# q and k in tiles of half-heads: rope in four operations per pair of tiles, and its tables made at the end of the first routing stage

## The chip, the cores and the metric

The kernel runs on one core of a Trainium2 chip, and the metric is its device time in microseconds. The core's engines run side by side, each its own list in order: PE multiplies matrices into PSUM, DVE and ACT work elementwise and can read PSUM, POOL works elementwise in SBUF and issues indirect DMAs, and SP does nothing but issue DMAs. They meet only at semaphores.

## What is computed

The input is a float32 tensor x of 2 x 2048 tokens of 256 features. Three sublayers are added to it: half of a mixture of experts, an attention, and the same half mixture again.

```
x = x + 0.5 * ffn(layernorm(x))      # top 2 of 8 experts, 640 slots each, 256 -> 1024 -> 256
x = x + attn(layernorm(x))           # 16 heads of 16, rope on positions 679 to 2047
x = x + 0.5 * ffn(layernorm(x))

rotate_half(v) = concat(-v[8:], v[:8])           # in each head
rope(v)        = v * cos + rotate_half(v) * sin  # for q and for k
```

So the first 8 numbers of a head become `x1*cos1 - x2*sin1` and the last 8 `x2*cos2 + x1*sin2`. The rows of cos and sin differ by position; the first 679 positions pass as they are (cos 1, sin 0).

## The kernel before

**Stages.** The program runs five stages one after the other, each a block of its own whose engines all leave it together: the first routing (`route(0)`, layer norm, choice of experts and indirect stores of rows to their slots), the first experts (`experts(0)`), `qkv`, `attention` with the second routing behind it, and the second experts. An engine that reaches the end of a block drains and then waits for the others.

**The qkv stage** works on eight chunks of 512 tokens. For chunk c:

- DVE takes layer-norm statistics of chunk c+2 (`stats`) and normalises chunk c+1 (`norm_apply`, L365, four operations of 256 elements).
- PE transposes the normalised chunk (`norm_turn`, L374), ACT copies the result to SBUF (`norm_evacuate`, L379).
- PE makes four tiles f = 0 to 3 (L1039) of 128 features by 512 tokens: q of heads 0 to 7, q of heads 8 to 15, and the same for k. A float32 product counts as two matmuls in the trace, so a tile has four. Two PSUM banks (`pQ`) take turns. Between them PE makes v (L1050).
- DVE applies the bias and rope to a tile (L1130 and L1133). A tile holds in partitions 0 to 63 the first halves of its heads and in 64 to 127 the second halves. One operation over 128 partitions makes `(q+bias)*cos` in `ta`; two operations over 64 partitions each make `(q+bias)*sin` in `tb`, read from the other half of the tile.
- POOL adds the two (L1087) into `tr`, ACT rounds it to the high part (L1071), POOL subtracts for the low part (L1091), SP stores both parts to `qk_parts` in DRAM (L1013).

**The order in each engine's list for one chunk** is written out by hand. DVE: rope f0, rope f1, `norm_apply` of c+1, v of the first half, rope f2, v of the second half, statistics of c+2, rope f3. PE: f0, f1, v, f2, v, transposes of c+1, f3. ACT: high part of f0, f1, f2, then the copy of the transposed chunk c+1, then the high part of f3. POOL: the two small operations of the layer norm of c+1, then for each tile its addition and the low part of the tile two before it.

**After the sixth chunk** SP waits until its parts are stored and then loads the first head pair (`load_parts`, L960 to L963) in front of the stores of the last two chunks. PE and DVE do 16 tiles of the row maxima of that pair at the end of the stage (L970 into `pQ`, L1163), and the attention stage goes on with them.

**The tables** `cosT` and `sinT` (128 partitions by 2048 positions) are made at the end of `experts(0)` in eight groups: DVE spreads four position tiles (L298), PE transposes (L307), ACT copies (L314). At the end of that stage SP also loads the weights of experts 0 and 1 for the second experts.

**In attention** SP loads the second head pair, makes eight small stores of slot data (L1244), and sends the first row maxima on (L1235), for which the first scores (L1295) wait. From there on each unit is paced by DVE's maxima (L1376).

## Time and profile before

| | |
|---|---|
| device time, median of 3 runs | 2362.2 us (2358.91 to 2364.97) |
| the profiled execution | 2359.29 us, span 2357.2 us |
| PE busy | 2089.3 us, 89% |
| DVE busy | 1963.9 us, 83% |
| ACT busy | 1319.9 us, 56% |
| POOL busy | 549.1 us, 23% |
| first routing, first experts | 0 to 126.5, 126.6 to 391.8 |
| qkv | 391.9 to 557.4 |
| attention to the end | 557.4 to 2357.2 |

Busy shares are means over stages that have different limits: what a change inside one stage is worth has to be read from the order of events in that stage. The time outside the span is 2.1 us. A row of the timeline merges neighbouring instructions of one kind, and its second number is how long the merged group took from first start to last end.

### The profile page before, as it was taken

How to read it: one execution, taken by the hardware profiler on the slowest of the kernel's cores; microseconds unless marked ns; L12 is line 12 of the kernel's file. 1: busy time of each engine (PE TensorE's matmuls, PEld its weight loads, DVE VectorE, ACT ScalarE, POOL GpSimd, SP SyncE). 2: the span in 40 equal slices, each digit the busy share in tenths (PEclk: the TensorE clock that was granted, in tenths of full speed). 3: DMA queues.
4: the chain of work that ended last, by engine and by line, in shares of the span. 5: the costliest groups of instructions: out<-in, count | busy, mean ns of one | idle time of the engine just before them, and what ended most of it. 6: DMA issues, size and time to landing. Idle time of an engine off the chain costs nothing. (4 is left out here: it accounts for less than half of the span.)

```text
span 2357.2 us, 41886 instructions
## 1 busy us (share of the span) xinstructions
PE 2089.3 (89%) x16849; PEld 1170.8 (50%) x16849; DVE 1963.9 (83%) x3742; ACT 1319.9 (56%) x1445; POOL 549.1 (23%) x596
## 2 busy tenths in 40 slices
PE   4379997777999999999999999999999995639998
PEld 3369995443333333333333333333333334539998
DVE  5557775988899999999999999999999925747775
ACT  2223332210577777777777777777777781223332
POOL 5745553662000000000000000000000002645554
PEclk9999997985799999999999999999999997769999
DMA  7624455232000100000000010000001013524443
GB/s 251 220 65 121 121 127 154 107 134 99 2 30 13 38 32 9 36 33 20 23 33 29 14 37 33 8 36 33 21 23 35 13 42 110 174 71 101 114 112 61
DMA packets 99299, 161.01 MB, mean 68 GB/s; under 512 B 15524, under 2 KB 70116, under 8 KB 95972
## 3 DMA queue, kind: packets, MB, share of 16 engines
q1 hardware_dynamic: 78980, 124.35, 15.6%
q0 software_dynamic: 17664, 27.41, 6.0%
q10 hardware_dynamic: 2464, 6.60, 0.7%
q8 instruction: 133, 2.18, 0.4%
q14 instruction: 58, 0.48, 0.1%
HBM read 94.15 MB, written 67.85 MB: 69 GB/s over the span
## 5 line engine op out<-in xcount | busy, mean ns | idle before, releaser
L1376 DVE TENSOR_REDUCE mx<-pM 128x1 f32<-128x512 f32 x2032 | 1274.8, 684 | 37.9 <-PE pM L970 37.2
L1363 ACT ACTIVATE pt<-pS 128x1024 f32<-128x1024 f32 x1024 | 1049.3, 1025 | 323.7 <-PE pS L1295 317.0
L1311 PE MATMUL pOv<-pt,vh 128*32 128x256 f32 x8192 | 656.7, 392 | 15.8 <-ACT oe L1353 12.9
L970 PE MATMUL pM<-hk,hq 48*128 48x512 f32 x2032 | 589.6, 509 | 11.9 <-DVE mx L1376 3.4
L970 PEld LDWEIGHTS pM<-hk,hq 48*128 48x128 f32 x2032 | 237.5, 187 | 462.0 <-DVE mx L1376 440.4
L1295 PE MATMUL pS<-hq,hk 50*128 50x512 f32 x2048 | 459.3, 403 | 0.0
L1311 PEld LDWEIGHTS pOv<-pt,vh 128*32 128x32 f32 x8192 | 162.4, 108 | 390.7 <-issue 209.8
L1431 POOL CAST mp<-mx 128x16 fp32r<-128x16 f32 x32 | 6.3, 196 | 1289.9 <-DVE mx L1384 1289.9
L854 ACT ACTIVATE hfe<-pHe,b1ce 128x640 f32<-128x640 f32 x128 | 101.9, 796 | 266.4 <-issue 194.1
L1295 PEld LDWEIGHTS pS<-hq,hk 50*128 50x128 f32 x2048 | 223.9, 188 | 16.9 <-issue 16.5
L577 POOL DMA_INDIRECT slots<-rowsr,destr x128 | 127.4, 996 | 50.1 <-issue 37.3
L379 ACT ACTIVATE xTr<-pTr 128x1024 f32<-128x1024 f32 x16 | 16.4, 1024 | 152.8 <-PE pTr L374 152.8
L897 DVE TENSOR_TENSOR ybe<-pOe,B 128x256 f32<-128x256 f32 x80 | 33.8, 422 | 79.7 <-PE pOe L818 79.7
L818 PE MATMUL pOe<-W2se0hi,hide0hi 128*128 128x256 f32 x320 | 91.9, 287 | 0.5 <-DVE hide0lo L889 0.5
L818 PE MATMUL pOe<-W2se1hi,hide1hi 128*128 128x256 f32 x320 | 91.9, 287 | 0.4 <-DVE hide1lo L889 0.4
L818 PE MATMUL pOe<-W2se0hi,hide0lo 128*128 128x256 f32 x320 | 90.5, 283 | 0.0
L818 PE MATMUL pOe<-W2se1hi,hide1lo 128*128 128x256 f32 x320 | 90.5, 283 | 0.0
L818 PE MATMUL pOe<-W2se0lo,hide0hi 128*128 128x256 f32 x320 | 90.5, 283 | 0.0
L818 PE MATMUL pOe<-W2se1lo,hide1hi 128*128 128x256 f32 x320 | 90.5, 283 | 0.0
L1039 PE MATMUL pQ<-xTq,wqk 128*128 128x512 f32 x128 | 72.4, 707 | 19.9 <-ACT xTq L379 19.9
L943 POOL DMA_INDIRECT resid<-Ye,XEe x40 | 71.7, 1792 | 66.2 <-issue 45.5
L943 POOL DMA_INDIRECT out<-Ye,XEe x40 | 71.6, 1789 | 66.4 <-issue 45.0
(159 smaller groups left out, 2705.1 us busy)
## 6 DMA issues: line engine op xcount, KB each, us to landing
W<-L_ffn_w SPq DMA_DIRECT2D x32, 1024.0 KB, 8.0
qk_parts<-spl SPq DMA_DIRECT2D x32, 512.0 KB, 2.8
XEe<-slots SPq DMA_DIRECT2D x16, 645.0 KB, 4.3
hq<-qk_parts SPq DMA_DIRECT2D x32, 256.0 KB
hk<-qk_parts SPq DMA_DIRECT2D x32, 256.0 KB
attn<-oe SPq DMA_DIRECT2D x64, 128.0 KB
slots<-empty ACTq DMA_DIRECT2D x8, 645.0 KB, 10.8
XR<-L_attn_x SPq DMA_DIRECT2D x8, 512.0 KB, 5.3
```

Of the source, the lines that this page charges most:

```text
L379: nc.scalar.activation(nb.xT[q][:], nb.pT[:], ACT.Copy).then_inc(nb.xT_ready, 1)
L577: nc.gpsimd.indirect_dma_start(out=slots, out_offset=bass.IndirectOffsetOnAxis(ap=dest[q][:, k, j:j + 1], axis=0), in_=rows[q][:, k, j, :] ...
L818: ins = nc.tensor.matmul(pO[:, (SLOT_TILES * q + j) % 2, 0:D], hid[b][:, f, j * P:(j + 1) * P], W2s[a][:, f, :], start=(f == 0 and n == 0) ...
L854: nc.scalar.activation(hf[f % HRING][:].rearrange("p (h c) -> p h c", h=2), pH[:, f % 2, :, 0:HH], ACT.Gelu, bias=b1c[q][:, f:f + 1]).then ...
L897: nc.vector.tensor_tensor(out=y[:], in0=pO[:, (SLOT_TILES * q + j) % 2, 0:D], in1=B2[q][:], op=ALU.add).then_inc(o_out, 1)
L943: nc.gpsimd.indirect_dma_start(out=resid[m], out_offset=bass.IndirectOffsetOnAxis(ap=XE[q][:].bitcast(I32)[:, j, D + 1:D + 2], axis=0), in ...
L970: return nc.tensor.matmul(bank, q[r:r + QROWS, t * P:(t + 1) * P], k[r:r + QROWS, j * CHUNK:(j + 1) * CHUNK], start=True, stop=True)
L1039: ins = nc.tensor.matmul(pQ[:, f % 2, :], wqk[:, k, f * P:(f + 1) * P], nb.xT[q][:, k, :], start=(k == 0), stop=(k == KD - 1))
L1295: ins = nc.tensor.matmul(pS[:, g, e, :], hk[r // 2][SIDE * e:SIDE * e + MROWS, u * P:(u + 1) * P], hq[r // 2][SIDE * e:SIDE * e + MROWS, c ...
L1311: ins = nc.tensor.matmul(pO[32 * j:32 * (j + 1), cols], vh[r // 2][:, u, e, :], pt[u % RING][:, g, e, cols], start=(u == 0 and part == 0), ...
L1363: nc.scalar.activation(pt[u % RING][:, g], pS[:, g], ACT.Exp, scale=DH ** -0.5).then_inc(exped, 1)
L1376: nc.vector.tensor_reduce(out=mx4[q][:, s:s + 1], in_=pM[:, bank[s], :], axis=AX.X, op=ALU.max).then_inc(m_reduced, 1)
```

## The change

The tiles are cut the other way: f = 0 is the first halves of q of all 16 heads, f = 1 the second halves of q, f = 2 and 3 the same for k. Rope then works on a pair of tiles with four operations over all 128 partitions, two per tile. It starts when both tiles of the pair are made; `pQ` has four banks in place of two, and `ta` and `tb` hold pairs. The sine and cosine rows now differ for first and second halves, so there are four tables in one tile `big`, made in 16 groups at the end of `route(0)`, where their loads and POOL's two memsets move too. To make room, `big` is also the four buffers of the exponentials in attention, two of the four store buffers of qkv lie in the second expert's weight tile, whose load moves from the end of `experts(0)` to the beginning of attention, and the sums of the second routing lie in the tile of v, so that SP waits there until v has been read. The biases are loaded in four DMAs in place of eight, and three loops of SP are unrolled. The lists of ACT, the place of `norm_apply` on DVE, and the place of the transposes on PE stay as they were.

```diff
-            for f in range(FT):
-                for s in range(2):
-                    src = b_qkv[0, f * P:(f + 1) * P].rearrange("(h s d) -> s h d", h=HT, s=2)[s]
-                    sp.dma_start(bqk[s * 64:(s + 1) * 64, f:f + 1], src).then_inc(small_loaded, 16)
+            for f in range(FT):
+                w, s = f // 2, f % 2
+                src = b_qkv[0, w * D:(w + 1) * D].rearrange("(h s d) -> s h d", h=H, s=2)[s]
+                sp.dma_start(bqk[:, f:f + 1], src).then_inc(small_loaded, 16)
```

The tables, in the new function `rope_tables`; its parts for DVE, PE and ACT stand at the end of those engines' lists in `route(0)`:

```diff
+            SOURCES = ((0, 0, 1.0), (0, 1, 1.0), (1, 0, -1.0), (1, 1, 1.0))
+            GROUPS = len(SOURCES) * KT // 4
+                for g in range(GROUPS):
+                    n, s, sign = SOURCES[g // 4]
+                    t0 = 4 * (g % 4)
+                    if g >= 2:
+                        dve.wait_ge(wide_turned, g - 1)
+                    src = tab[:, n, t0:t0 + 4, s * HALF:(s + 1) * HALF].unsqueeze(2).to_broadcast([P, 4, H, HALF])
+                    dst = wide[:, g % 2].rearrange("p t (h d) -> p t h d", h=H)
+                    nc.vector.tensor_scalar(dst, src, sign, None, ALU.mult).then_inc(wide_made, 1)
```

The end of SP's list in `experts(0)`:

```diff
-                        for q in range(2):
-                            sp.wait_ge(o_out, SLOT_TILES * (NE - 1 + q))
-                            load_weights(sp, q, q)
+                        sp.wait_ge(o_out, SLOT_TILES * (NE - 1))
+                        load_weights(sp, 0, 0)
```

In qkv, the buffers and PE's list:

```diff
-                pQ = ps(scope, "pQ", [P, 2, CHUNK])
+                spl = [sb(scope, f"spl{r}", [P, PARTS, CHUNK], F32R)[:] for r in range(2)]
+                spl += [W1[1][:, r].rearrange("p (a t) -> p a t", a=PARTS).bitcast(F32R) for r in range(2)]
+                pQ = ps(scope, "pQ", [P, FT, CHUNK])
                                 if f == 3 and not (last and q):
                                     turn(c + 1, 1 - q)
-                                wait(pe, q_read, FT * c + f - 1)
+                                if f % 2 == 0:
+                                    wait(pe, q_read, FT * (c - 1) + f + 2)
```

Rope on DVE:

```diff
-                        dve.wait_ge(q_made, n + 1)
-                        wait(dve, summed, n - 1)
-                        nc.vector.scalar_tensor_tensor(out=ta[k % 2][:], in0=pQ[:, f % 2, :], scalar=bqk[:, f:f + 1], in1=cs,
-                                                       op0=ALU.add, op1=ALU.mult)
-                        for a, b in ((0, 64), (64, 0)):
-                            ins = nc.vector.scalar_tensor_tensor(out=tb[k % 2][a:a + 64, :], in0=pQ[b:b + 64, f % 2, :],
-                                                                 scalar=bqk[b:b + 64, f:f + 1], in1=sn[b:b + 64, :],
-                                                                 op0=ALU.add, op1=ALU.mult)
-                        ins.then_inc(q_read, 1)
+                        dve.wait_ge(q_made, n + 2)
+                        wait(dve, summed, n - 2)
+                        for s in range(2):
+                            own, other = f + s, f + 1 - s
+                            nc.vector.scalar_tensor_tensor(out=ta[p][:, s], in0=pQ[:, own, :], scalar=bqk[:, own:own + 1],
+                                                           in1=big[:, s, at], op0=ALU.add, op1=ALU.mult)
+                            nc.vector.scalar_tensor_tensor(out=tb[p][:, s], in0=pQ[:, other, :], scalar=bqk[:, other:other + 1],
+                                                           in1=big[:, 2 + s, at], op0=ALU.add, op1=ALU.mult).then_inc(q_read, 1)
-                            rope(n, k, 2 * (i % 2) + q)
+                            if f % 2 == 0:
+                                rope(n, k, 2 * (i % 2) + q)
                             if f == 1 and more:
                                 norm_apply(dve, nb, c + 1, 1 - q)
```

In attention:

```diff
-                pt = [sb(scope, f"pt{r}", [P, 2, 2, CHUNK]) for r in range(RING)]
+                pt = [big[:, r].rearrange("p (g e t) -> p g e t", g=2, e=2) for r in range(RING)]
                             load_parts(sp, 1, hq[1], hk[1], hd_loaded[1])
+                            load_weights(sp, 1, 1)
...
+                    sp.wait_ge(v_ready, PAIRS)
                     for q in range(2):
                         load_sums(sp, 0, q, num, rcp, o_loaded)
```

## Rows read from the trace of the kernel before

**Rows 1.** The qkv stage: length, busy us (count) by engine, PE clock, DMA share, GB/s.

```profile
404.00:557.40 153.40, 115.37 (x328) 61.96 (x328) 125.50 (x204) 26.61 (x41) 87.75 (x77) 0.84 0.36 130
```

**Rows 2.** Timeline of DVE in qkv: start, duration, instruction, count, idle before with releaser.

```profile
412.70 2.43 DVE L365 TENSOR_SCALAR xnq<-XR,mvq,rsq 128x256 f32<-128x256 f32 x4
...
474.69 0.75 DVE L1130 SCALAR_TENSOR_TENSOR ta<-pQ,bqk,cosT 128x512 f32<-128x512 f32 x1 [1.66 <-PE pQ L1039]
...
479.32 3.28 DVE L365 TENSOR_SCALAR xnq<-XR,mvq,rsq 128x256 f32<-128x256 f32 x4
...
483.87 1.51 DVE L1133 SCALAR_TENSOR_TENSOR tb<-pQ,bqk,sinT 64x512 f32<-64x512 f32 x2
...
487.87 0.72 DVE L1130 SCALAR_TENSOR_TENSOR ta<-pQ,bqk,cosT 128x512 f32<-128x512 f32 x1
...
491.77 0.75 DVE L1130 SCALAR_TENSOR_TENSOR ta<-pQ,bqk,cosT 128x512 f32<-128x512 f32 x1 [1.65 <-PE pQ L1039]
```

**Rows 3.** Timeline of PE in qkv, the same columns.

```profile
404.11 6.25 PE L1039 MATMUL pQ<-xTq,wqk 128*128 128x512 f32 x8 [1.11 <-ACT xTq L379]
...
482.66 1.09 PE L374 MATMUL pTq<-ident,xnq 128*128 128x128 f32 x8 [1.11 <-DVE xnq L365]
483.58 1.88 PE L1039 MATMUL pQ<-xTq,wqk 128*128 128x512 f32 x4
488.36 5.09 PE L1039 MATMUL pQ<-xTq,wqk 128*128 128x512 f32 x8 [2.89 <-ACT xTq L379]
...
522.51 6.78 PE L1039 MATMUL pQ<-xTq,wqk 128*128 128x512 f32 x8 [2.89 <-ACT xTq L379]
```

**Rows 4.** Timelines of POOL (three rows) and ACT (two rows) in the same chunk.

```profile
479.52 1.34 POOL L1087 TENSOR_TENSOR tr<-ta,tb 128x512 f32<-128x512 f32 x1
480.82 1.31 POOL L1091 TENSOR_TENSOR spl<-tr,spl 128x512 fp32r<-128x512 f32 x1
485.47 1.26 POOL L1087 TENSOR_TENSOR tr<-ta,tb 128x512 f32<-128x512 f32 x1 [3.34 <-DVE tb L1133]
...
486.76 0.63 ACT L1071 ACTIVATE spl<-tr 128x512 fp32r<-128x512 f32 x1 [5.25 <-POOL tr L1087]
487.30 1.01 ACT L379 ACTIVATE xTq<-pTq 128x1024 f32<-128x1024 f32 x1
```

**Rows 5.** Timelines of POOL, SP and PE where the first head pair is loaded.

```profile
514.96 1.31 POOL L1091 TENSOR_TENSOR spl<-tr,spl 128x512 fp32r<-128x512 f32 x1
...
519.36 0.78 SPq L960 DMA_DIRECT2D hq<-qk_parts  x1
...
543.69 0.80 PE L970 MATMUL pQ<-hk,hq 48*128 48x512 f32 x2 [7.52 <-DMA hk<-qk_parts]
```

**Rows 6.** End of experts(0): last indirect DMA, its landing, the landing before, POOL's drain.

```profile
380.55 1.56 POOL L943 DMA_INDIRECT resid<-Ye,XEe  x1 [1.32 <-DVE Ye L900]
...
DMA to landing us min/median/max: 7.6/7.6/7.6
...
DMA to landing us min/median/max: 3.8/3.8/3.8
...
L728 POOLq DRAIN  x2: 3309/3309/3309, 388.3 to 2353.6; - x2
```

**Rows 7.** End of route(0): POOL's drain and DVE's last row; table transposes later.

```profile
L400 POOLq DRAIN  x2: 5277/5288/5299, 121.1 to 2090.4; - x2
...
103.00 0.17 DVE L685 TENSOR_TENSOR rowsr<-gater,gsumr 128x8 f32<-128x8 f32 x1
...
381.76 4.24 PE L307 MATMUL pOe<-ident,wide 128*128 128x128 f32 x20 [0.39 <-DVE wide L298]
```

**Rows 8.** Timeline of SP at the beginning of attention, and PE's first scores.

```profile
569.25 20.63 SPq L1244 DMA_DIRECT2D slots<-meta  x7
592.87 1.43 SPq L1235 DMA_DIRECT2D hq<-mt  x2
...
598.94 1.11 PE L1295 MATMUL pS<-hq,hk 50*128 50x512 f32 x2
```

More of the change, by code:

```diff
@@ L306, in tensor @@
                     for j in range(4):
-                        last = nc.tensor.transpose(prep.banks[g % 2][:, j * P:(j + 1) * P], wide[:, g % 2, j, :], ident[:])
+                        last = nc.tensor.transpose(bank[:, g % 2, j * P:(j + 1) * P], wide[:, g % 2, j, :], ident[:])
                     last.then_inc(wide_turned, 1)
             def scalar(act):
-                for g in range(8):
+                for g in range(GROUPS):
                     act.wait_ge(wide_turned, g + 1)
-                    dst = (cosT, sinT)[g // 4][:, (g % 4) * CHUNK:(g % 4 + 1) * CHUNK]
-                    nc.scalar.activation(dst, prep.banks[g % 2], ACT.Copy).then_inc(tab_written, 1)
@@ L315, in scalar @@
-                act.wait_ge(tab_written, 8)
-            prep.sync, prep.gpsimd, prep.vector, prep.tensor, prep.scalar = sync, gpsimd, vector, tensor, scalar
+                    dst = big[:, g // 4, (g % 4) * CHUNK:(g % 4 + 1) * CHUNK]
+                    nc.scalar.activation(dst, bank[:, g % 2, :], ACT.Copy).then_inc(tab_written, 1)
+                act.wait_ge(tab_written, GROUPS)
+            tables.sync, tables.gpsimd, tables.vector, tables.tensor, tables.scalar = sync, gpsimd, vector, tensor, scalar
@@ L457, in _ @@
                                 load(2 * i + q, q, i)
+                        tables.sync(sp)
                         quarter = N // 4
@@ L544, in _ @@
                     pair_loop(pe, None, head, body, NCH // 2)
+                    if not project:
+                        tables.tensor(pe)
                 @block.scalar
@@ L568, in _ @@
                     pair_loop(act, None, head, body, NCH // 2)
+                    if not project:
+                        tables.scalar(act)
                 @block.gpsimd
@@ L591, in head @@
                         norm_rstd(pool, nb, 1, 1)
+                        if not project:
+                            tables.gpsimd(pool)
                         pool.wait_ge(slots_ready, 16 * NE * (m + 1))
@@ L723, in _ @@
                     pair_loop(dve, steps, head, body, NCH // 2)
+                    if not project:
+                        tables.vector(dve)
         def experts(m):
@@ L751, in experts @@
                 block = scope.enter_context(nc.Block())
-                if prep:
-                    prep.banks = [pO[:, g, :] for g in range(2)]
                 GROUPS = [(0, 2), (2, 4), (4, 5)]
@@ L1001, in _ @@
                         load(q, q, 0)
-                    with sp.Fori(1, NCH // 2) as i:
+                    for i in range(1, NCH // 2):
                         for q in range(2):
@@ L1010, in store @@
                             b, qc = i // 2, 2 * (i % 2) + q
-                            base = (b * FT + f) * PARTS * P
-                            dst = qk_parts[bass.ds(base, PARTS * P), bass.ds(qc * CHUNK, CHUNK)].rearrange("(a p) t -> p a t", a=PARTS)
-                            sp.dma_start(dst, spl[k % RING][:].bitcast(F32)).then_inc(stored[k % RING], 16)
-                    with sp.Fori(0, NCH // 2 - 1) as i:
+                            parts = qk_parts.rearrange("(b w a s p) t -> b w s p a t", b=B, w=2, a=PARTS, s=2)
+                            dst = parts[b, f // 2, f % 2, :, :, qc * CHUNK:(qc + 1) * CHUNK]
+                            sp.dma_start(dst, spl[k % RING].bitcast(F32)).then_inc(stored[k % RING], 16)
+                    for i in range(NCH // 2 - 1):
                         store(i, 0, ITEMS)
@@ L1086, in add @@
                         wait(pool, low, n - RING + 1)
-                        nc.gpsimd.tensor_tensor(out=tr[k % RING][:], in0=ta[k % 2][:], in1=tb[k % 2][:], op=ALU.add).then_inc(summed, 1)
+                        p, s = (k // 2) % 2, k % 2
+                        nc.gpsimd.tensor_tensor(out=tr[k % RING][:], in0=ta[p][:, s], in1=tb[p][:, s], op=ALU.add).then_inc(summed, 1)
                     def lowest(n, r):
```

98 lines of the change are left out of this document (45 added, 53 removed).

## The prediction, made before the changed kernel ran

> **What bounds the kernel now.** I read the busy times by stage first, then the timelines of single engines in qkv, then the ends of the blocks. Attention is paced by DVE's maxima, and nothing in it is changed but addresses and one load, so the change lives in qkv and at the seams around it. In qkv DVE is busy 125.50 of 153.40 us [rows 1], which looks like the bound. The timelines say more. A steady chunk takes 491.77 - 474.69 = 17.08 us, and of these DVE waits 1.66 us for PE's tile [rows 2]. So DVE's own work is 15.4 us, and the rest is a chain from DVE through POOL, ACT and PE back to DVE. That chain has to be followed, since the change makes DVE's part shorter and the chain's steps coarser. The stage does not end with DVE either: PE starts the maxima when the first head pair has landed, at 543.69 after 7.52 us of waiting [rows 5]. That load is issued when the parts of the sixth chunk are stored. So what counts is when the sixth chunk is through.
>
> **Rope itself.** Two operations over 64 partitions take 1.51 us, and one over 128 takes 0.75 [rows 2]: the price is per operation. A pair of tiles now takes 4 x 0.755 = 3.02 us in place of 6 x 0.755 = 4.53. That is 3.02 us per chunk and 24.2 us over eight chunks, if DVE's list set the pace.
>
> **What the pairing adds.** Call R0 and R1 the rope of the q pair and of the k pair. R1 may start only when tile f3 is made. On PE f3 stands behind the transposes of the next chunk, and these wait for `norm_apply`, which on DVE stands right behind R0. Before, rope f2, both v copies and the statistics lay between `norm_apply` and rope f3 and covered this. Now only one v copy does. In the same way R0 of the next chunk needs two tiles from PE, before one. ACT's copy of the transposed chunk still stands behind the high part of f2, which needs the first half of R1. So every step of a chunk is in one ring, and its length is a sum. With t the start of R1:
>
> 1. Two operations of R1: 1.51 us. From the end of such an operation, 483.87 + 1.51 = 485.38, through POOL's addition at 485.47, ACT's rounding at 486.76 and its copy at 487.30 to PE's start at 488.36 are 2.98 us [rows 2 to 4]. PE starts f0 at t + 4.49.
> 2. PE makes f0 and f1, eight matmuls. At the upper clock that is 2 x 1.88 = 3.76 us; after 2.89 us of idleness it took 5.09 in one chunk and 6.78 in another [rows 3]. PE will now have been idle 4.5 us each time (from just before t to t + 4.49). I take the middle of the last two, 5.9; the bounds are 3.76 and 6.78. DVE is free by then: v and statistics took 487.87 - 485.38 = 2.5 us [rows 2], so it waits from about t + 5.5.
> 3. R0: 3.02 us.
> 4. `norm_apply`. Its four operations took 2.43 us where POOL added one tile beside them and 3.28 where POOL ran two and the end of a third; they ended 482.60 - 482.13 = 0.47 us after POOL's last [rows 2, 4]. After R0 POOL has the addition of f0, begun 1.42 us before R0's end, the low part of f2, the addition of f1 and the low part of f3. The first takes 1.26 us, as the addition that ran alone, the others 1.30 each, as from 479.52 to 480.82 [rows 4]; they end 5.16 - 1.42 = 3.7 us after R0, and `norm_apply` 0.47 later: 4.2 us, bounds 2.4 and 4.3.
> 5. Transposes and f3: from 482.60 to 483.58 + 1.88 = 485.46 are 2.86 us [rows 3].
>
> The ring is 4.49 + 5.9 + 3.02 + 4.2 + 2.86 = 20.5 us against 17.08 before. The work taken from DVE becomes waiting and 3.4 us more are added.
>
> On step 4 the Trainium skill agrees with the rows: "GPSIMD Engine Reference", section Key points, says that GpSimd shares its SBUF interfaces with VectorE and contends with some of its operations.
>
> **The end of experts(0).** DVE, PE and ACT lose the table work there, but they were not last. POOL's last indirect DMA, issued at 380.55, took 7.6 us to land where the one before took 3.8, and then POOL drained for 3.31 us from 388.3 [rows 6]. The weights of expert 1 were loading beside it. That load is gone, so the landing should take 3.8 again: -3.8 us, bounds -4.5 and 0.
>
> **From there to the load.** Chunk 0: PE starts at 404.11 - 3.8 = 400.3, makes both tiles in 6.25 [rows 3], R0 ends at 409.6, `norm_apply` has one addition beside it (2.43 [rows 2]), transposes and f3 take 2.86: R1 starts at 414.9. Five rings later it starts for the sixth chunk at 517.4. The low part of that chunk's f3 is made behind R0 of the seventh: 4.49 + 5.9 + 3.02 + 3.7 = 17.1 later, 534.5. Before, that low part ended at 514.96 + 1.31 = 516.27 and the load began 3.09 us later [rows 5]. So the load begins at 537.6 against 519.36: +18.3 us. Written with the ring P, it begins at 414.65 + 6P, and the change is even at P = 17.45. The load itself keeps its 24.3 us, and R1 of the last chunk, which has no `norm_apply` in front, is done some 3 us before it lands. Attention starts 18.3 us later.
>
> **The tables in route(0).** DVE is done at 103.2 there, and the block stays open until 121.1 + 5.28 = 126.4 for POOL's scatters and drain [rows 7]. Sixteen groups of four transposes at 4.24 / 20 = 0.21 us are 13.6 us, with 1.5 for the first spread and the last copy, which ends near 118.3. The cover is 8 us; the cost is 0 unless they run 60% slower. POOL's memsets lie where it waits for statistics. Should DVE's 16 operations slow POOL's scatters as they slow its additions (0.05 us each, 1.31 against 1.26 [rows 4]), that is 0.8 us at most. I take 0. The four bias DMAs less and the table loads leave SP where nobody waits: 0.
>
> **The weights in attention.** Three DMAs now stand on SP between `load_parts` and the eight small stores, behind which the first row maxima are sent. SP was done with the stores at 589.88 and waited for the maxima until 592.87, 3.0 us [rows 8]. Three issues cost some 1.5 us, and the scores began at 598.94 with PE kept busy by maxima until then. I take 0, bounds 0 and +6. The wait for v in front of the sums, the new place of the exponentials and the unrolled loops: 0; by the code POOL has copied the last of v a unit earlier.
>
> **Sum.** 2359.3 + 18.3 = 2377.6 against the profiled execution, which lies 2.9 below the median of the runs; for the median I say 2380.5. About 0.3% (7 us) is what a measurement can tell from no change.
>
> **The rivals.**
>
> *A warm ring.* PE is back at the upper clock when f0 begins: step 2 is 3.76, P = 18.4, the load begins at 525.1, +5.7 us, 2368. For it: the mean clock of the stage was 0.84 [rows 1], so PE is at the upper level most of the time. Against it: after a shorter idleness, 2.89 us, the two tiles took 5.09 or 6.78 us [rows 3].
>
> *A cold ring.* PE is at 1.2 GHz in step 2 and in step 5 as well: 6.78, and there half of 6.78 in place of 1.88 and 0.9 more for the transposes, P = 23.8, +38 us, 2400. For it: 4.5 us of idleness before f0 and some 1.6 before the transposes. Against it: before the transposes PE has just done 20 matmuls in a row, and now its transposes ran at the upper clock behind 1.11 us of idleness [rows 3].
>
> *DVE's list sets the pace,* the other side. If f3 did not wait for `norm_apply`, the ring would be 15.4 - 3.0 + 0.9 = 13.3 us, the load would begin 6 x 3.8 + 3.8 = 27 us earlier, 2335. It decides from a ring below 17.45. For it: DVE is the busiest engine of a chunk. Against it: the lists as quoted. The rule for this side is in the Trainium skill, "VectorE: DVE Perf Modes", section Rules for kernel authors: for chained operations reduce the number of operations. By it alone the whole 24 us come back.
>
> *The row maxima come late in attention.* SP took 20.63 us for seven of its small stores [rows 8], so it is held up there behind the load of the head pair. If 2 MB of weights in front of them add a third of that, 7 + 1.5 - 3.0 = 5.5 us come on top: 2386.
>
> **How the numbers follow.** Forecast (ring 19.6 to 21.4) 0.48, warm 0.15, cold 0.14, DVE's pace 0.10, late maxima 0.10, anything else 0.03. The warm case and what is left of the bounds (a shorter `norm_apply` among them) are 0.14 within 0.3%. The DVE case is 0.10 faster. The rest, 0.76, is slower. The range 2364 to 2398 takes in the warm case with the experts' gain at its best and nearly all of the cold one; the DVE case and the edge are left out.
>
> **What would show it.** Right: rope in 64 + 64 operations of 0.75 us, DVE idle some 5 us before R0 and some 2.2 before R1 of each chunk, both behind PE's `pQ`; chunks of 20 us; first head pair loaded near 538; POOL's last DMA of experts(0) landing in 4 us; the first block no longer than before. Wrong: chunks of 17 us or less, a clock above 0.84 in qkv, `norm_apply` under 3 us, or the first scores more than 42 us behind the start of attention.

## The result, and the profile of the changed kernel

| | before | after |
|---|---|---|
| median (lowest to highest), 4 runs each | 2360.55 us (2358.31 to 2364.97) | 2383.89 us (2380.24 to 2386.63) |
| profiled execution, its span | 2359.3, 2357.2 us | 2382.18, 2380.3 us |
| start of attention (first maxima of its own block) | 557.4 | 574.55 |
| first scores | 598.94 | 619.17 |

The ratio is 1.0096 with a 95% interval of 1.0077 to 1.0115: the change makes the kernel 23 us slower. The forecast was 2380.5 us, slower.

The stage first, with the columns of [rows 1], from the first f0 to the start of attention, and beside it the end of route(0):

```profile
401.30:574.50 173.20, 121.13 (x328) 64.24 (x328) 100.87 (x172) 26.55 (x39) 88.22 (x76) 0.82 0.31 115
...
115.78 1.19 ACT L292 ACTIVATE big<-pTr 128x512 f32<-128x512 f32 x2 [0.21 <-PE pTr L285]
```

The stage is 19.8 us longer (173.20 against 153.40), and DVE is busy 100.87 us in it in place of 125.50, 24.6 us less. Added up one by one, the rope operations fell from 71.7 to 47.6 us, by 24.1, as "Rope itself" says (24.2). The near equality with 24.6 is chance: `norm_apply` rose from 24.0 to 27.8 us, and operations that overlap, as below, count once in DVE's busy time. What was saved went into waiting. The last table copy ends at 116.97, inside route(0).

A chunk on DVE, where [rows 2] showed 17.08 us from one f0 to the next (columns: start, duration, instruction, count, idle before with its releaser):

```profile
485.53 0.75 DVE L1146 SCALAR_TENSOR_TENSOR ta<-pQ,bqk,big 128x512 f32<-128x512 f32 x1 [5.46 <-PE pQ L1052]
486.20 0.74 DVE L1148 SCALAR_TENSOR_TENSOR tb<-pQ,bqk,big 128x512 f32<-128x512 f32 x1
486.86 0.74 DVE L1146 SCALAR_TENSOR_TENSOR ta<-pQ,bqk,big 128x512 f32<-128x512 f32 x1
487.51 0.74 DVE L1148 SCALAR_TENSOR_TENSOR tb<-pQ,bqk,big 128x512 f32<-128x512 f32 x1
488.17 4.23 DVE L378 TENSOR_SCALAR xnq<-XR,mvq,rsq 128x256 f32<-128x256 f32 x4
...
495.31 0.75 DVE L1146 SCALAR_TENSOR_TENSOR ta<-pQ,bqk,big 128x512 f32<-128x512 f32 x1 [2.31 <-PE pQ L1052]
495.97 0.74 DVE L1148 SCALAR_TENSOR_TENSOR tb<-pQ,bqk,big 128x512 f32<-128x512 f32 x1
...
505.97 0.75 DVE L1146 SCALAR_TENSOR_TENSOR ta<-pQ,bqk,big 128x512 f32<-128x512 f32 x1 [5.51 <-PE pQ L1052]
```

R0 and R1 are the rope of the q pair and of the k pair, as in the prediction. R0 starts at 485.53 and again at 505.97: 20.44 us. Over the steady part of the stage its starts lie at 444.54, 464.99, 485.53, 505.97, 526.44 and 546.90, so the ring is 20.47 us on average. DVE waits 5.46 us before R0 and 2.31 before R1, both for PE's `pQ`. The same chunk on PE, ACT and POOL, where [rows 3, 4] showed the kernel before:

```profile
492.45 1.09 PE L387 MATMUL pTq<-ident,xnq 128*128 128x128 f32 x8 [1.79 <-DVE xnq L378]
493.38 1.88 PE L1052 MATMUL pQ<-xTq,wqk 128*128 128x512 f32 x4
499.69 6.25 PE L1052 MATMUL pQ<-xTq,wqk 128*128 128x512 f32 x8 [4.42 <-ACT xTq L392]
...
498.09 0.63 ACT L1084 ACTIVATE W<-tr 128x512 fp32r<-128x512 f32 x1 [6.45 <-POOL tr L1101]
498.63 1.01 ACT L392 ACTIVATE xTq<-pTq 128x1024 f32<-128x1024 f32 x1
...
488.25 1.46 POOL L1105 TENSOR_TENSOR W<-tr,W 128x512 fp32r<-128x512 f32 x1
489.67 1.31 POOL L1101 TENSOR_TENSOR tr<-ta,tb 128x512 f32<-128x512 f32 x1
490.94 1.31 POOL L1105 TENSOR_TENSOR W<-tr,W 128x512 fp32r<-128x512 f32 x1
496.79 1.26 POOL L1101 TENSOR_TENSOR tr<-ta,tb 128x512 f32<-128x512 f32 x1 [4.55 <-DVE tb L1148]
```

The ring can be walked here: R1 starts at 495.31, its second operation lets POOL add at 496.79, ACT rounds at 498.09 and copies at 498.63, PE starts f0 at 499.69 after 4.42 us of idleness and needs 6.25 us for two tiles, DVE's R0 starts at 505.97.

The end of experts(0), with [rows 6] for before (POOL's last indirect DMA, its landing, and the first memset of qkv behind it):

```profile
381.38 1.56 POOL L956 DMA_INDIRECT resid<-Ye,XEe  x1 [1.32 <-DVE Ye L915]
...
DMA to landing us min/median/max: 3.7/3.7/3.7
...
388.84 1.80 POOL L1117 MEMSET hk<- 32x2048 f32 x1 [5.91 <-POOLq L751]
```

From the last issue to the next block it is 388.84 - 381.38 = 7.46 us; before it was 11.3.

The beginning of attention, with [rows 8] for before:

```profile
585.51 0.46 SPq L170 DMA_DIRECT2D W<-L_ffn_w  x1
...
587.13 20.16 SPq L172 DMA_DIRECT2D B<-L_ffn_b  x1
607.33 8.81 SPq L1259 DMA_DIRECT2D slots<-meta  x8
616.18 1.46 SPq L1249 DMA_DIRECT2D hq<-mt  x2
...
619.17 0.79 PE L1311 MATMUL pS<-hq,hk 50*128 50x512 f32 x2 [2.43 <-DMA hq<-mt]
...
626.06 0.63 PE L1311 MATMUL pS<-hq,hk 50*128 50x512 f32 x2
...
628.22 0.63 PE L1311 MATMUL pS<-hq,hk 50*128 50x512 f32 x2
...
645.21 0.40 PE L1311 MATMUL pS<-hq,hk 50*128 50x512 f32 x2
...
647.73 0.40 PE L1311 MATMUL pS<-hq,hk 50*128 50x512 f32 x2
```

SP issues the three weight DMAs at 585.51 to 587.13 and is then held for 20.16 us at the third. The eight small stores follow, and the first row maxima leave at 616.18, at once behind them. The scores start at 619.17, 44.6 us behind the start of attention (41.5 before), and PE has waited 2.43 us for them. From then on a half unit (scores, sums and two maxima) takes 2.16 us (626.06 to 628.22) at the lower clock, and 1.26 us from 645.21 on (647.73 is two half units later). Before, the upper clock came at 614.5.

The sum of the profiled executions: the start of attention is 17.1 us later, the first scores 3.1 us more, and the lower clock holds on 10.4 us longer behind them, which costs 10.4 x (1 - 1.26 / 2.16) = 4.3 us. That makes 24.6; the sends of the maxima of the steady units are in fact all 24.2 to 24.5 us later (748.16 against 723.69). Behind attention 1.3 us come back. The spans differ by 23.1.

### The profile page after: what moved, and what is told of

It is laid out like the page before. It is cut to its first block and busy times, and to the rows that moved or that the text cites. A ratio compares the mean times of both kernels' runs of the same rounds, so it can differ in the third digit from the quotient of the medians.

```text
span 2380.3 us, 41805 instructions
## 1 busy us (share of the span) xinstructions
PE 2103.3 (88%) x16881; PEld 1176.9 (49%) x16881; DVE 1942.3 (82%) x3710; ACT 1324.9 (56%) x1453; POOL 549.0 (23%) x596
## 3 DMA queue, kind: packets, MB, share of 16 engines
q1 hardware_dynamic: 78980, 124.35, 15.7%
## 5 line engine op out<-in xcount | busy, mean ns | idle before, releaser
L1379 ACT ACTIVATE big<-pS 128x1024 f32<-128x1024 f32 x1024 | 1049.6, 1025 | 330.7 <-PE pS L1311 324.9
L1327 PE MATMUL pOv<-big,vh 128*32 128x256 f32 x8192 | 658.9, 393 | 15.9 <-ACT oe L1369 13.0
L1327 PEld LDWEIGHTS pOv<-big,vh 128*32 128x32 f32 x8192 | 162.5, 108 | 391.7 <-issue 212.2
L1311 PEld LDWEIGHTS pS<-hq,hk 50*128 50x128 f32 x2048 | 224.7, 188 | 19.9 <-issue 19.4
L1052 PE MATMUL pQ<-xTq,wqk 128*128 128x512 f32 x128 | 78.0, 755 | 32.1 <-ACT xTq L392 32.1
```

Source lines behind the costliest of these rows:

```text
L1052: ins = nc.tensor.matmul(pQ[:, f, :], wqk[:, k, f * P:(f + 1) * P], nb.xT[q][:, k, :], start=(k == 0), stop=(k == KD - 1))
L1311: ins = nc.tensor.matmul(pS[:, g, e, :], hk[r // 2][SIDE * e:SIDE * e + MROWS, u * P:(u + 1) * P], hq[r // 2][SIDE * e:SIDE * e + MROWS, c ...
L1327: ins = nc.tensor.matmul(pO[32 * j:32 * (j + 1), cols], vh[r // 2][:, u, e, :], pt[u % RING][:, g, e, cols], start=(u == 0 and part == 0), ...
L1379: nc.scalar.activation(pt[u % RING][:, g], pS[:, g], ACT.Exp, scale=DH ** -0.5).then_inc(exped, 1)
```

## The experiments

All are edits of the kernel before or of the changed one, in qkv or at its seams. A chunk below is the mean distance of ACT's copies of the transposes (from the third to the eighth; the first two rings are shorter), and "load" is the first DMA of the first head pair, at 519.36 before and 536.07 after.

| run | from | chunk, us: expected, measured | load at | median us (runs) | ratio to before, 95% |
|---|---|---|---|---|---|
| before | | 17.0 | 519.36 | 2360.55 (4) | 1 |
| after | | 20.5, 20.3 | 536.07 | 2383.89 (4) | 1.0096 (1.0077 to 1.0115) |
| e1 weights late | after | none stated, 20.4 | 538.28 | 2382.44 (6) | 1.0070 (1.0045 to 1.0095) |
| e2 copy first | after | 14.9, 17.5 | 519.51 | 2372.27 (10) | 1.0038 (1.0020 to 1.0057) |
| e3 busy PE | after | 18.0, 27.0 | 578.85 | 2435.62 (4) | 1.0284 (1.0247 to 1.0321) |
| e4 weights moved | before | none stated, 17.1 | 516.66 | 2365.62 (12) | 1.0010 (0.9988 to 1.0032) |
| e5 split wait | after | 18.6, 18.9 | 527.20 | 2377.80 (8) | 1.0068 (1.0040 to 1.0095) |
| e6 norm first | after | 18.5, 17.8 | 523.76 | 2371.59 (8) | 1.0056 (1.0029 to 1.0083) |
| e7 both first | after | 13, 14.7 | 508.09 | 2357.11 (10) | 0.9982 (0.9960 to 1.0004) |
| e8 both first | before | 14 to 15.4, 18.5 | 528.49 | 2368.87 (10) | 1.0053 (1.0033 to 1.0074) |
| e9 busy PE, short | after | 17.9, 17.9 | 524.14 | 2366.36 (1) | single run |
| e10 one rotation | before | 15.0, 14.9 | 504.99 | 2352.54 (8) | 0.9954 (0.9933 to 0.9975) |
| e11 opened | after | 13.3, 13.4 | 498.27 | 2339.61 (4) | 0.9877 (0.9837 to 0.9917) |
| e12 opened | before | 16.3 to 17.3, 15.4 | 512.30 | 2357.50 (10) | 0.9975 (0.9949 to 1.0001) |

The ratios are to runs of the kernel before in the same session. The changed kernel ran in the first session only, and the kernel before had medians of 2358.8 to 2368.0 us in the later ones, so a difference of medians to the changed kernel is good to some 10 us. One kernel's times scatter by 6 to 23 us within a session and follow the mean clock (the kernel before: 2354.4 us at 0.952, 2377.0 at 0.942). So a mechanism is read from the traces below, and the medians only bound it.

**Is it the clock?** e3 and e9 keep PE busy in the gap ahead of f0.

```
+    if not (isinstance(i, int) and i == 0 and q == 0):
+        wait(pe, q_read, FT * (c - 1) + 2)
+        for d in range(16):        # e9: range(5)
+            nc.tensor.matmul(pQ[:, 0, :], wqk[:, 0, 0:P], nb.xT[1 - q][:, 0, :], start=True, stop=True)
     pe.wait_ge(nb.xT_ready, c + 1)
```

> The changed kernel, with sixteen extra matmuls on TensorE between the last work of a chunk and the wait for the next one's transposes; their results are overwritten by f0. They fill the 4.4 us of idleness and leave every wait as it was. Theory: the clock falls behind these 4.4 us and costs step 2 of the ring its 2.5 us (6.25 against 3.76): f0 and f1 in about 3.8 us, a chunk of 18.0 us, the load 6 x 2.5 = 15 us earlier, 2369 us. Rival: the two tiles are slow for another reason (operands, the bank that DVE reads): they stay at 6.2 us, the time at 2384 or a little above.

The filling was mis-sized: a matmul of this kind is two instructions of 0.43 us, so sixteen took 13.9 us and not 4 (468.86 to 482.76 in the trace). The chunk was 27.0 us, which the ring gives too: from R1 at 469.06 to f0 at 482.59 are 13.5 us in place of 4.4, and the tiles take 3.6 in place of 6.25: 20.5 + 9.1 - 2.6 = 27.0. The size was put right in e9.

> The changed kernel with five extra matmuls in place of sixteen between the chunks. Sixteen took some 13 us (each is two instructions of 0.43 us), far more than the gap of 4.4 us that they were to fill, and a chunk took 27.0 us; f0 and f1 behind them took 3.6. Five should take 4.3 us and just fill the gap. Theory: f0 and f1 at the upper clock, 3.6 in place of 6.2 us, a chunk of 17.9 us, the load of the first head pair 6 x 2.6 = 15.6 us earlier than in the changed kernel, at 520.5. Rival: the ring is held by something that passes the clock by, and a chunk stays at 20 us.

PE in a chunk of e9 (the same columns):

```profile
465.47 1.09 PE L387 MATMUL pTq<-ident,xnq 128*128 128x128 f32 x8 [1.79 <-DVE xnq L378]
466.40 1.88 PE L1056 MATMUL pQ<-xTq,wqk 128*128 128x512 f32 x4
468.12 4.46 PE L1048 MATMUL pQ<-xTq,wqk 128*128 128x512 f32 x10
472.71 3.70 PE L1056 MATMUL pQ<-xTq,wqk 128*128 128x512 f32 x8
```

The extra matmuls end as the copy arrives, and f0 and f1 take 3.70 us in place of 6.25. The chunk is 17.90 us, six times in a row, and the granted clock over these chunks is 1.00, where the changed kernel has 0.86. So of the ring's 20.5 us, 2.6 are the lower clock behind 4.4 us of idleness, and no wait was touched. The load came 11.9 us earlier and not 15.6, since the first rings of the changed kernel were short already (18.3, 19.6 and 19.6 us).

**Is it a ring, and which links hold it?** e2 opens one link, e6 the other, e7 both.

```
 # e2: ScalarE
-    if k % FT == 3 and not (last and k >= FT):
+    if k % FT == 2 and not (last and k >= FT):
         evacuate(2 * i + k // FT + 1, 1 - k // FT)
 # e6: VectorE
-    if f == 1 and more:
+    if f == 0 and more:                 # and ahead of rope
         norm_apply(dve, nb, c + 1, 1 - q)
```

> The changed kernel, with ACT's copy of the next chunk's transposes moved ahead of its rounding of f2, which is all that couples R1 to PE's next chunk. Theory (the ring): PE can start f0 as soon as f3 is made, so the 4.4 us between R1 and f0 go, PE is not idle there and makes f0 and f1 in 3.8 us; the new ring is R1 2.6, v and statistics 2.5, R0 2.6, norm_apply 4.2, transposes and f3 2.9 = 14.9 us. The load of the first head pair begins 6 x 5.6 = 33 us earlier, 2350 us. Rival: pairing by itself costs the time, through DVE's and POOL's share of the work, and a chunk stays at 18 us or above: 2369 us or more.

Neither the 14.9 nor the 18, but close to the rival: 17.5 us, and 2372.3 us, which is in the rival's range. The link opened, but what it had covered came up. DVE then runs R1, v, statistics and R0 in one go, so four of POOL's steps lie beside `norm_apply`, and it waits 0.1 us for rstd; and PE's idleness moves ahead of the transposes, which run at the lower clock:

```profile
476.06 5.05 DVE L378 TENSOR_SCALAR xnq<-XR,mvq,rsq 128x256 f32<-128x256 f32 x4
...
481.17 1.97 PE L387 MATMUL pTq<-ident,xnq 128*128 128x128 f32 x8 [4.45 <-DVE xnq L378]
482.93 5.81 PE L1052 MATMUL pQ<-xTq,wqk 128*128 128x512 f32 x12
```

`norm_apply` 5.05 us in place of 4.2, the transposes 1.97 in place of 1.09, behind 4.45 us of idleness, and 5.81 us for f3 and the two tiles behind it, which at the pace of e9's 3.70 for eight would be 5.55.

> The changed kernel, with norm_apply of the next chunk moved ahead of R0 on VectorE. It then lies in the 5.5 us for which DVE waited there, and PE's transposes no longer wait for it. Theory (the ring): R1 to f0 4.4, f0 and f1 at the lower clock 6.25, then PE's own list v, f2, v, transposes, f3 in 1.7 + 1.7 + 1.7 + 0.9 + 1.9 = 7.9: 18.5 us per chunk, 2372 us; norm_apply under 2.5 us, since POOL waits beside it. Rival: DVE's own list (13.2 us busy in a chunk) paces the stage after all: 14 us or less, 2345 us.

17.8 us, 2371.6 us: near the theory, far from the rival. `norm_apply` took 1.38 us (`458.64 1.38 DVE L378`), under the 2.5 expected, and PE still idled 4.42 us ahead of f0. That the chunk is shorter than 18.5 comes from f0 and f1, which took 5.2 to 5.4 us in most chunks and not 6.25.

> The changed kernel with both moves: ACT's copy of the transposes ahead of the rounding of f2, and norm_apply ahead of R0. Neither alone opens the ring (the copy alone left 17.3 us: norm_apply 5.05 us beside four POOL operations, then transposes at the lower clock behind 4.45 us of idleness). Theory: with both, PE makes the tiles of the next chunk while DVE ropes this one, and what is left is R1's first half, POOL's five steps until the next rstd, norm_apply and R0: about 13 us a chunk, PE at the upper clock, DVE without a wait over 3 us: 6 x 7.4 = 44 us less, 2340 us. Rival: the pairing still waits for two tiles twice per chunk and takes 16 us or more: 2358 us or above.

14.7 us, half way between the theory and the rival, and 2357.1 us, which is next to the rival's 2358 and some 27 us below the changed kernel. The largest part of what is missing is a wait that had been hidden in the ring:

```profile
468.49 1.38 DVE L378 TENSOR_SCALAR xnq<-XR,mvq,rsq 128x256 f32<-128x256 f32 x4 [4.41 <-POOL rsq L371]
...
465.76 1.26 POOL L1105 TENSOR_TENSOR spl<-tr,spl 128x512 fp32r<-128x512 f32 x1
...
467.31 1.04 POOL L371 TENSOR_TENSOR rsq<-veq,mhalf 128x4 f32<-128x4 f32 x1
```

DVE stands 4.41 us for `rsq`, whose two steps are behind POOL's additions and low parts of f2, f3 and of the two tiles before. It is 2.7 to 4.4 us in the steady chunks, and where a chunk is longer than 14.1 us DVE waits for PE's `pQ` as well (2.34 us at 475.44).

**How much of it is waiting for two tiles at once?** e5 keeps the pairs and waits for each tile by itself.

```
+    dve.wait_ge(q_made, n + 1)
+    part(ta, 0, f, True)
+    part(tb, 1, f, False)
     dve.wait_ge(q_made, n + 2)
+    part(tb, 0, f + 1, False).then_inc(q_read, 1)
+    part(ta, 1, f + 1, True).then_inc(q_read, 1)
```

> The changed kernel, with each pair's four operations in another order and with two waits in place of one: the two that read the first tile run when that tile is made, the two that read the second when the second is. Theory (the ring): two of R0's four operations leave the ring (1.3 us), and the first sum of R1 is complete one operation later than before: 20.5 - 1.3 - 1.3 + 0.7 = 18.6 us per chunk, the load of the first head pair 6 x 1.9 = 11 us earlier, 2373 us. Rival: what costs is that R1's tile f3 stands behind norm_apply and the clock, whatever R0 waits for: a chunk of 20 us or more.

18.9 us against 18.6 expected (it alternates between 18.1 and 19.4, with PE's 5.4 or 6.6 us for two tiles behind 3.76 us of idleness), and 2377.8 us. So the coarse handover is 1.6 us of the 3.4 by which the changed ring is longer than the chunk before.

**What is an operation less worth where the handover stays?** e10 is the kernel before with one rotation operation in place of two. It leaves out the exchange of the halves, so its q and k are wrong.

```
-    for a, b in ((0, 64), (64, 0)):
-        ins = nc.vector.scalar_tensor_tensor(out=tb[k % 2][a:a + 64, :], in0=pQ[b:b + 64, f % 2, :], ...
+    ins = nc.vector.scalar_tensor_tensor(out=tb[k % 2][:], in0=pQ[:, f % 2, :], ...
```

> The kernel before, with the rotated product of a tile made by one operation over 128 partitions in place of two over 64; it leaves out the exchange of the halves, so q and k are rotated wrongly. Each tile keeps its own handover: it takes one operation from each tile, as the change does, without the pairing. Theory: the saving of 0.755 us lies three times in the ring of the kernel before (f2 to POOL's sum, f0, f1, of which 0.1 us is waiting for f1): 2.1 us, a chunk of 15.0 us against 17.1, the load of the first head pair 6 x 2.1 = 12.6 us earlier, at 507, 2347 us. Rival: the price of an operation over 64 partitions is not what holds the chunk back, so 16.5 us or more, 2357 us.

14.9 us, the load at 505, 2352.5 us. The same count of operations as in the changed kernel, and the chunk is 5.5 us shorter than there: that is the pairing with what came with it. The gain over the kernel before is 2.1 us, as expected, though not only for the reason given. DVE's four rope steps became 4.0 us shorter (8 x 0.66 in place of 9.26), and `norm_apply` became 1.5 us longer, 4.80 us at 482.42 in place of 3.28.

**The seams.** e4 makes the change's move of the weights in the kernel before, e1 takes the weights out of SP's way in the changed one.

```
 # e4, at the end of experts(0)
-    for q in range(2):
-        sp.wait_ge(o_out, SLOT_TILES * (NE - 1 + q))
-        load_weights(sp, q, q)
+    sp.wait_ge(o_out, SLOT_TILES * (NE - 1))
+    load_weights(sp, 0, 0)
 # e4, in attention, ahead of the small stores; e1 moves it behind max_to_rows
+    load_weights(sp, 1, 1)
```

> The kernel before, with nothing but the weights of expert 1 moved from the end of experts(0) into attention, behind load_parts and in front of the small stores, as in the changed kernel. It tells the two seams from the ring. Theory: 3.9 us less between POOL's last DMA and the end of experts(0) (11.3 to 7.5), 7.3 us more in attention (3.1 until the first scores, 4.2 by the clock behind them): 2360.5 + 3.4 = 2364 us. Rival: the late writes of the changed kernel came from the new layout of the parts, not from the weights: 2356.7 us.

> The changed kernel, with the three weight DMAs of expert 1 issued behind the first row-maxima writes instead of in front of the eight small stores. Theory: in the changed kernel these 2 MB delayed the small stores, so that the first writes left at 616.18, 41.6 us behind the start of attention, where the kernel before sent them 35.4 us behind it; the first scores came 3.1 us later (44.6 against 41.5 us), TensorE stayed on the lower clock 25.9 instead of 15.3 us behind them, and the steady units ran 24.4 us late where attention had started 17.1 us late. All 7.3 us should go: about 2376.6 us, the first scores 41.5 us behind the start of attention, the upper clock some 15 us behind them. Rival: the writes are late for the head pair's own load, which held SP 20 us in both kernels, and the clock is an accident of one run: no change, 2384.

SP and PE, first e4, then e1:

```profile
567.48 20.05 SPq L173 DMA_DIRECT2D B<-L_ffn_b  x1
...
596.43 1.46 SPq L1234 DMA_DIRECT2D hq<-mt  x2
...
600.32 0.79 PE L1295 MATMUL pS<-hq,hk 50*128 50x512 f32 x2 [3.23 <-DMA hq<-mt]
```

```profile
586.90 21.68 SPq L1258 DMA_DIRECT2D slots<-meta  x8
611.37 1.45 SPq L1249 DMA_DIRECT2D hq<-mt  x2
...
617.46 1.11 PE L1312 MATMUL pS<-hq,hk 50*128 50x512 f32 x2
```

In e4 POOL's last DMA is issued at 380.83 and qkv begins at 388.39: 7.6 us for 11.3, as in the changed kernel. Its scores start 45.4 us behind the start of attention (554.89), 3.9 more than before; in e1 they start 41.5 us behind it (575.95). So the two seams are the weights' and are settled: -3.8 and +3 to 4 us. The clock behind the scores is not. The 4.3 us that the lower clock cost in the changed kernel were expected to go in e1; there it held on for 43.6 us (617.46 to 661.08), against 26.0 in the changed kernel and 15.6 in the one before. That half of the theory fell. (In e4 it was 21.7.) e1's trace is also of its slowest run, 2394.39 us, and shows why it is slow: besides these 43.6 us the clock fell once more late in attention, to 0.50 from 1905 to 1915, where a stretch between two sends of the maxima takes 44.9 us in place of 39.2. The medians of e1 and of the changed kernel can't be told apart, e4's change of 4.4 us is inside its interval.

**Can the four operations pay?** e11 is the changed kernel with both links open, the statistics and rstd of the chunk after next made earlier, and the weights late. e12 is the kernel before with the same, and four banks for its tiles.

```
 # e11, on top of e2, e6 and e1: VectorE, then GpSimd
-    if f == 3 and not last:
+    if f == 1 and not last:
         stats(c + 2, q, i + 1)
-    if k % FT == 0 and not (last and k >= FT):
-        norm_rstd(pool, nb, 2 * i + k // FT + 1, 1 - k // FT)
+    if k % FT == 2 and not last:
+        norm_rstd(pool, nb, 2 * i + k // FT + 2, k // FT)
```

> The kernel before with the same two moves (the copy of the transposes ahead of the rounding of f2, norm_apply ahead of the rope of f0), rope in three operations per tile as it was. It tells what the four operations per pair are worth once no ring holds them back. Theory: a chunk of DVE's own work, 15.4 us less what norm_apply gains without POOL beside it: 14 to 15.4 us, 2344 to 2352 us, and 1.5 to 2 us a chunk behind the changed kernel with both moves. Rival: PE or POOL paces both kernels then, and their chunks are equally long.

This theory fell: 18.5 us, slower than the kernel before. Two banks are not enough once `norm_apply` is out of the way: PE stood for DVE's rope ahead of f1 (0.7 to 1.1 us) and of f2,

```profile
463.97 3.78 PE L1039 MATMUL pQ<-xTq,wqk 128*128 128x512 f32 x4 [3.90 <-DVE tb L1133]
...
479.29 1.38 DVE L365 TENSOR_SCALAR xnq<-XR,mvq,rsq 128x256 f32<-128x256 f32 x4 [4.03 <-POOL rsq L358]
```

3.90 us there, at the lower clock behind it (3.78 us for four matmuls), and `norm_apply` waited 4.03 us for rstd, as in e7. The changed kernel with the same two moves has 14.7 us. Of the 3.8 us between them 2.2 would be the operations, if they are worth here what they are between e11 and e12 below; the rest would be the four banks that the pairing brought with it. Neither share was measured alone.

> The changed kernel with both moves, and besides: the statistics of the chunk after next are made behind R0 instead of behind R1, where DVE waited for f3, POOL's rstd for them comes ahead of its additions of f2 and f3, and the weights of expert 1 are loaded behind the first row-maxima writes. With both moves alone norm_apply waited 4.4 us for rstd, which stood behind four of POOL's steps, and a chunk took 15.0 us on average. Theory: without that wait DVE's own 13.3 us pace the chunk (norm_apply beside POOL's steps again, 4 to 5 us): 6 x 1.7 = 10 us less and 3.1 us at the start of attention, 2344 us. Rival: POOL (11.6 us of steps in a chunk) or the clock holds it at 15 us: 2354 us, the 3.1 alone.

13.4 us and 2339.6 us, 1.2% faster than the kernel before (0.9837 to 0.9917) and some 44 us below the changed one. DVE's list paces every second chunk:

```profile
457.32 4.70 DVE L378 TENSOR_SCALAR xnq<-XR,mvq,rsq 128x256 f32<-128x256 f32 x4
461.94 0.74 DVE L1147 SCALAR_TENSOR_TENSOR ta<-pQ,bqk,big 128x512 f32<-128x512 f32 x1
...
469.08 0.75 DVE L1147 SCALAR_TENSOR_TENSOR ta<-pQ,bqk,big 128x512 f32<-128x512 f32 x1 [2.01 <-PE pQ L1052]
...
455.88 5.40 PE L1052 MATMUL pQ<-xTq,wqk 128*128 128x512 f32 x8 [2.59 <-ACT xTq L392]
```

The chunks alternate between 12.9 and 14.1 us. In the short ones DVE has no wait, and `norm_apply` is at 4.70 us beside four of POOL's steps. In the long ones DVE waits 2.0 us for PE, whose two tiles take 5.40 us behind 2.59 us of idleness, so there the clock still costs something, as the rival said. The scores start 41.5 us behind the start of attention (535.92).

> The kernel before, opened in the same way as the last version of the changed kernel (copy of the transposes first, norm_apply ahead of the rope of f0, statistics and rstd of the chunk after next earlier), and with four banks for q and k in place of two; rope stays three operations per tile, each tile with its own handover, and the weights stay at the end of experts(0). With the first two moves alone the kernel before had a chunk of 18.5 us: with two banks PE waited for rope before each tile. Theory: a chunk is DVE's own list, 13.5 us of the opened changed kernel and 3.8 us for twelve rope operations of 0.76 in place of eight of 0.66: 16.3 to 17.3 us, the load of the first head pair near 515 to 521, 2357 to 2363 us; so the four operations are worth some 20 us once no ring holds them. Rival: PE or POOL paces both opened kernels, 15 us or less, 2350 us or below.

15.7 us from copy to copy in the steady part (the table's 15.4 takes in a last one of 14.1), DVE without any wait:

```profile
465.52 1.51 DVE L1134 SCALAR_TENSOR_TENSOR tb<-pQ,bqk,sinT 64x512 f32<-64x512 f32 x2
467.07 3.54 DVE L365 TENSOR_SCALAR xnq<-XR,mvq,rsq 128x256 f32<-128x256 f32 x4
470.53 0.74 DVE L1131 SCALAR_TENSOR_TENSOR ta<-pQ,bqk,cosT 128x512 f32<-128x512 f32 x1
```

The expected 16.3 to 17.3 was too high, since `norm_apply` meets less of POOL's work here (3.54 us). Between the two opened kernels a chunk differs by 2.2 us and the load by 14.0 us. Of these 14.0 us 2.6 are the weights at the end of experts(0), since e11's first copy of the transposes is that much earlier (400.19 against 402.84). The other 11.4 us are what four operations per pair in place of six are worth, 0.5% of the time. The medians, 2339.6 and 2357.5 us, lie 18 us apart, but they are of different sessions (the kernel before 2368.0 and 2360.6), and the lower clock held on for 13.4 us behind e11's first scores and for 39.3 behind e12's, so they can't give this price.

## Why the prediction was right, step by step

**Rope itself.** 24.2 us of operations were to go, 24.1 went, added up one by one. The step was mis-sized in one point: four operations over 128 partitions take 2.64 us and not 3.02, since each starts 0.66 us behind the one before, although it lasts 0.75. Counted from start to start a pair went from 4.63 us (474.69 to 479.32) to 2.64.

**Step 1** (R1 to f0): 4.49 said, 499.69 - 495.31 = 4.38 measured.

**Step 2** (f0 and f1 behind the idleness): 5.9 said, 6.21 to 6.27 in five of the seven chunks behind chunk 0 and 5.4 in the other two, the first. The bound of 6.78 was not reached. e9 shows that it is the clock: 3.70 without the idleness. The warm ring's 18.4 was what PE would give without idleness, and e9's 17.9 is that ring. Against the warm ring the prediction named only 5.09 and 6.78 us, but the kernel before also has two chunks in which the two tiles ran at full speed behind idleness:

```profile
420.90 3.78 PE L1039 MATMUL pQ<-xTq,wqk 128*128 128x512 f32 x8 [2.78 <-ACT xTq L379]
...
437.54 3.79 PE L1039 MATMUL pQ<-xTq,wqk 128*128 128x512 f32 x8 [1.55 <-ACT xTq L379]
```

So the rows spoke less clearly for a slow step 2 than it says, and 5.9 was a choice between outcomes that all occurred, which came out well. With 4.42 us of idleness no chunk of the changed kernel or of e6 had less than 5.17.

**Step 3** (R0): 3.02 said, 2.64 measured, the same mis-sizing as above. It and step 2 cancel.

**Step 4** (`norm_apply`): 4.2 said, 4.23 measured, with three of POOL's operations beside it, at 488.25, 489.67 and 490.94. e6 with POOL idle beside it: 1.38. The trace agrees with what the prediction cited of the Trainium skill, "GPSIMD Engine Reference", section Key points, and gives it a size: a factor of 3.

**Step 5** (transposes and f3): 2.86 said; from the end of `norm_apply` at 492.40 to R1 at 495.31 are 2.91. The cold ring fell here: the transposes ran at the upper clock (1.09) behind 1.79 us of idleness. In e2, behind 4.45 us, they did not.

**The ring:** 20.5 said, 20.47 measured.

**The rival "DVE's list sets the pace"** had its condition right. Its 13.3 us are close to e11's 13.4, in part by chance: e11's mean is of 12.9 and 14.1 us, with `norm_apply` at 3.8 to 4.7 us. It took both links and rstd to get there: one link alone (e2, e6) or both without rstd (e7) did not do it. The rule that stood beside it, of the Trainium skill, "VectorE: DVE Perf Modes", section Rules for kernel authors (fewer chained operations), is borne out by e10, where nothing but the number of operations changed, and not by the changed kernel, where the pairing made the ring longer by more than the operations took from it.

**Experts(0):** the DMA and the drain became 3.86 us shorter (11.32 to 7.46), -3.8 said. The block ended only 3.0 us earlier, since route(0) ended 0.4 later and the first gather of experts(0) landed another 0.4 later. The tables' cost in route(0) was taken as 0 with 0.8 as its bound; POOL's last scatter starts at 118.47 against 117.94 there.

**Up to the load:** chunk 0's R1 at 415.17 (414.9 said), chunk 5's at 515.75 (517.4), the load at 536.07 (537.6), attention 17.1 us later (18.3). What is missing lies in the first two rings, where f0 and f1 took 5.4: the five rings took 100.6 us and not 102.5.

**Weights in attention:** 0 taken, bounds 0 and +6. This is the term that was wrong. By the late-maxima rival SP would be held a third longer; it was held 41.6 us behind the start of attention in place of 35.4, and 3.1 of these 6.2 reached the scores, since PE had maxima to do until then. The remaining 4.3 us of the profiled run are the clock behind the scores. So +3.1 is this term, and the +4.3 are of a kind that the prediction did not have at all: a stretch at the lower clock whose length is not tied to the change.

**The signs.** The waits of DVE (5.5 and 2.3 us), chunks of 20 us, a landing of 3.7 us, the load near 538 and a clock of 0.82 came as said. Two signs against the prediction came too, both small: the first scores 44.6 us behind the start of attention where 42 was the limit, and a first block 0.4 us longer.

**The time:** 2380.5 said, 2383.9 measured. For the profiled execution it was 2377.6 said and 2382.2 measured: 17.1 for 18.3, then +3.1, +4.3 and -1.3 for what was taken as nothing. The median lay 1.7 above it and not 2.9. So the ring, which decided the sign, was foreseen step by step, and 3.4 us of distance is luck in part, since errors of both signs cancel in it.

## What to carry to other kernels

When an engine is nearly always busy and still waits a little in each round, follow one round from engine to engine back to its start before counting operations: work taken out of one engine is worth only what the whole ring becomes shorter by (2.1 us in e10), and a handover in pairs lengthens each link that waits for the second of the two. Open the ring first (what can be made a round earlier, what copy stands behind an unrelated one, how many banks the maker may run ahead), one link at a time, and look each time at which wait has taken its place; then fewer operations pay, here 2.2 us of 15.7 per chunk. Ahead of a small store that the next stage waits for, put no large load on the same queue.

## What the runs showed of the hardware

- Operations of DVE that follow each other over the same 128 partitions start 0.66 us apart, although each lasts 0.75 (485.53, 486.20, 486.86, 487.51 above); those over 64 partitions that read one half and write the other start 0.76 apart and count in full [rows 2]. In e10, with 128 partitions throughout, the kernel before has the 0.66 too. The Trainium skill, "VectorE: DVE Perf Modes", section Two Vector instructions with no wait between them, has a rule for this: an instruction is held until the one in front has finished when its output or an input starts in another quadrant of partitions than before. The traces agree with it, and give the hold here as 0.1 us per operation.
- `norm_apply` (four operations over 128x256) takes 1.38 us alone, 2.4 to 3.3 beside one or two of POOL's steps [rows 2], 4.23 beside three, 4.70 (e11) and 5.05 (e2) beside four.
- PE's two tiles take 3.6 to 3.7 us without idleness ahead of them (e3, e9). Behind 4.42 us of it they took 5.2 to 6.7 us in every chunk of the changed kernel and of e6. Behind less, both occur: 3.70 us in five chunks and 5.40 in two of e10, behind 0.8 to 2.0 us, and 3.78 behind 2.78 us but 5.1 to 6.8 behind 2.89 in the kernel before. The first chunk's 5.94 stood behind 1.11 us, and there the transposes ahead of it ran slow already (1.97).
- Behind the first scores PE stays at 1.2 GHz for a time that differs from trace to trace and fits no order that these runs show: 10.9 us (e9), 13.4 (e11), 15.2 (e7), 15.6 (before, e8), 17.6 (e10), 19.6 (e6), 21.7 (e4), 26.0 (after), 28.2 (e2, e5), 36.8 (e3), 39.3 (e12), 43.6 (e1). PE has no idleness in it (25.00 of 25.00 us busy from 620 to 645 in the changed kernel). Each such microsecond costs 0.42. The lower level begins earlier, about when the first head pair is waited for: the kernel before has 0.50 from 540 us on, and e3, where PE was kept busy through qkv (clock 0.95), fell with the first row maxima, behind 2.91 us of idleness at 603.89, and stayed there until about 700. Its maxima then took 1.39 us each.
- The clock can fall once more late in attention, for 10 to 17 us, as in e1 (1903 to 1917), e2, e3, e9, e10 and e11; the other eight traces have no such stretch before their last scores. One kernel's runs scatter by up to 23 us and their mean clock by 0.010. By estimate some 45 us more or less at the lower clock would do both (half of 45 in 2360 is 0.0095, and 45 x 0.42 = 19 us). What sets the length of these stretches stays open.
